# Where the tiles of a gated cross-attention and mixture-of-experts layer lie in SBUF, and the order of two VectorE statistics

**Profile.** The page is one execution under the profiler, slowest core; times in us unless marked ns, Lnnn a source line. Parts: engine busy times, 40 slices in busy tenths (PEclk is TensorE's granted clock), DMA queues, the critical chain, the costliest instruction groups (busy, mean ns, idle before and its releaser), DMA issues.

```text
span 59.6 us, 1338 instructions; the slowest of 8 cores (59.1 to 59.6 us)
## 1 busy us (share of the span) xinstructions
PE 53.1 (89%) x497; PEld 43.7 (73%) x497; DVE 31.6 (53%) x92; ACT 27.2 (46%) x66; POOL 34.2 (57%) x40
## 2 busy tenths in 40 slices
PE   2999998999999992929999999998999999999930
PEld 0435874558478862319999999978999999999920
DVE  1996366799950877642203999997403112060620
ACT  0822268501367990045990817354090826355000
POOL 3964500419999950310599999979999981000000
PEclk9999999999999999999999999999999999999999
DMA  0661179999980008996997500000000000000011
GB/s 0 171 149 25 14 198 371 146 245 294 308 251 3 0 11 212 258 258 206 290 267 173 119 25 11 5 0 0 0 0 0 0 0 0 11 0 0 0 44 44
DMA packets 2902, 6.12 MB, mean 103 GB/s; under 512 B 576, under 2 KB 1600, under 8 KB 2896
## 3 DMA queue, kind: packets, MB, share of 16 engines
q1 hardware_dynamic: 2576, 5.86, 37.7%
q10 hardware_dynamic: 288, 0.15, 0.9%
q0 software_dynamic: 32, 0.04, 0.5%
HBM read 5.91 MB, written 0.13 MB: 101 GB/s over the span
## 4 chain that ended last, share of the span: by engine, by line
PE 60%; DVE 21%; POOL 7%; issue 4%; ACT 4%
PE psum L841 18%; PE psum L653 8%; POOL exp_neg_z L244 5%; PE psum L705 4%; PE psum L711 3%; PE psum L829 3%; PE psum L830 3%; PE psum L831 3%; PE psum L730 3%; PE psum L723 3%; DVE beats L566 2%; DVE beats L576 2%; DVE psum L464 2%; ACT probT L332 2%; DVE gated_top L600 2%
## 5 line engine op out<-in xcount | busy, mean ns | idle before, releaser
L374 ACT ACTIVATE act<-psum,small 128x256 f32<-128x256 f32 x36 | 14.1, 475 | 12.6 <-PE psum L831 12.2
L841 PE MATMUL psum<-w_raw,act 128*128 128x128 f32 x144 | 17.5, 276 | 0.4 <-DVE moe L621 0.4
L841 PEld LDWEIGHTS psum<-w_raw,act 128*128 128x128 f32 x144 | 16.8, 192 | 0.6 <-DVE moe L621 0.6
L252 POOL TENSOR_TENSOR w_low<-w_raw,w_high 128x512 fp32r<-128x512 f32 x9 | 11.5, 1286 | 0.0
L621 DVE SCALAR_TENSOR_TENSOR moe<-psum,weight,moe 128x128 f32<-128x128 f32 x16 | 4.9, 346 | 12.0 <-PE psum L841 12.0
L829 PE MATMUL psum<-f_high,w_high 128*128 128x256 f32 x32 | 9.7, 303 | 0.0
L831 PE MATMUL psum<-f_low,w_high 128*128 128x256 f32 x32 | 9.0, 282 | 0.0
L830 PE MATMUL psum<-f_high,w_low 128*128 128x256 f32 x32 | 9.0, 282 | 0.0
L248 POOL CAST w_high<-w_raw 128x512 fp32r<-128x512 f32 x9 | 5.6, 625 | 5.3 <-DMA w_raw<-wffn_in 5.3
L653 PE MATMUL psum<-idle 128*128 128x512 bf16 x17 | 6.3, 543 | 1.1 <-DVE idle L396 1.1
L830 PEld LDWEIGHTS psum<-f_high,w_low 128*128 128x128 f32 x32 | 6.1, 191 | 0.0
(11 more groups left out here) (121 smaller groups left out, 77.0 us busy)
## 6 DMA issues: line engine op xcount, KB each, us to landing
w_raw<-wffn_in SPq DMA_DIRECT2D x9, 512.0 KB, 7.6
bd_rows<-bd_in SPq DMA_DIRECT2D x1, 576.0 KB, 12.2
x<-x_in SPq DMA_DIRECT2D x1, 128.0 KB, 3.0
ctxT<-ctxT_in ACTq DMA_DIRECT2D x1, 128.0 KB, 2.8
wkq<-wkq_in SPq DMA_DIRECT2D x1, 128.0 KB, 2.7
out<-moe SPq DMA_DIRECT2D x2, 64.0 KB, 1.6
wv<-wv_in SPq DMA_DIRECT2D x1, 64.0 KB, 4.2
wo<-wo_in SPq DMA_DIRECT2D x1, 64.0 KB, 4.7
```

What stands on the lines that cost most here:

```text
L252: g.tensor_tensor(w_low[:, i, :], w_raw[:, i, 0:F], w_high[:, i, :].bitcast(f32), ALU.subtract).then_inc(s_wl, 1)
L374: a.activation(act[:, n % ACT_SLOTS, :], up_psum(n), ACT.Gelu, bias=bu[:, n:n + 1]).then_inc(s_ge, 1)
L841: last = mm(y_psum(i, b), act[:, (FC * i + c) % ACT_SLOTS, seq(b)], w_raw[:, i, F + P * c:F + P * (c + 1)], start=(c == 0), stop=(c == FC ...
```

**Old kernel.**

| what | value |
|---|---|
| median of 3 runs | 61.32 us (61.17 to 61.32) |
| the profiled execution's own time | 61.36 us |
| its span on the slowest core (core 3) | 59.6 us |
| spans of the 8 cores | 59.1 to 59.6 us |
| TensorE busy | 53.1 us, 89% of the span |
| VectorE busy | 31.6 us |
| GpSimd busy | 34.2 us |
| ScalarE busy | 27.2 us |
| chain that ended last | TensorE 60%, VectorE 21%, GpSimd 7% |

**Reference program.**

```python
x = x + tanh(g_xattn[0]) * xattn(layernorm(x), ctx, ctx, mask, Wq, Wk, Wv, Wo)   # (16, 128, 128) f32
x = x + tanh(g_ffn[0]) * ffn(layernorm(x), ...)
# ffn: h = 128, F = 512, E = 8 experts, top 2
scores = sigmoid(x_flat @ gate_w.T + gate_bias)
top_scores, top_idx = top_k(scores, 2)            # divided by their sum, put into w (T, E)
a1 = gelu(einsum('th,efh->etf', x_flat, Wu) + bu)
y = einsum('etf,ehf->eth', a1, Wd) + bd
out = einsum('te,eth->th', w, y) + (gelu(x_flat @ sWu.T + sbu) @ sWd.T + sbd) * 0.1
```

**Change tried.** Eleven declarations, of the tiles `w_raw`, `w_high`, `w_low`, `f`, `f_high`, `f_low`, `act`, `ctxT`, `wkq`, `wv`, `wo`, `q_parts`, `k_parts`, `probT` and `x`, move ahead of all others, so that these tiles begin at the front of SBUF; each has a size that is a multiple of 512 bytes per partition. Before, small tiles stood ahead of them, `row_open` (4 bytes), `row` (296) and `small` (176) among them. In `norm2_stats` the aggregation of sequence 0 comes ahead of the wait for sequence 1. In `turn_o` the wait on the exponentials is kept for the first piece of each sequence alone.

```diff
@@ -61,6 +61,16 @@
             return psum[:, 512 * i + first:512 * i + first + size]
 
 
+        w_raw = sb("w_raw", [P, E1, 2 * F], f32)
+        w_high, w_low = sb("w_high", [P, E1, F], f32r), sb("w_low", [P, E1, F], f32r)
+        f = sb("f", [P, TOK], f32)
+        f_high, f_low = sb("f_high", [P, TOK], f32r), sb("f_low", [P, TOK], f32r)
+        act = sb("act", [P, ACT_SLOTS, TOK], f32)
+        ctxT, wkq, wv = sb("ctxT", [P, TOK], f32), sb("wkq", [P, 2 * D], f32), sb("wv", [P, D], f32)
+        wo = sb("wo", [P, D], f32)
+        q_parts, k_parts = sb("q_parts", [P, GROUPS, TOK], f32r), sb("k_parts", [P, GROUPS, TOK], f32r)
+        probT = sb("probT", [P, UNITS, GROUPS * P], f32)
+        x = sb("x", [P, NB, D], f32)
         identf, identb = sb("identf", [P, P], f32), sb("identb", [P, P], bf16)
         ident_strip = sb("ident_strip", [P, P // STRIPS], f32)
         spread = sb("spread", [P, 4, P], f32r)
@@ -71,39 +81,29 @@
         small = sb("small", [P, small_in.shape[1]], f32)
         bu, gate_w = small[:, 0:CH], small[:, CH:CH + E]
         bd_rows, weighed = sb("bd_rows", [P, E1, D], f32), sb("weighed", [P, NB, E1, D], f32)
-        ctxT, wkq, wv = sb("ctxT", [P, TOK], f32), sb("wkq", [P, 2 * D], f32), sb("wv", [P, D], f32)
         wk, wq = wkq[:, 0:D], wkq[:, D:]
-        wo = sb("wo", [P, D], f32)
-        w_raw = sb("w_raw", [P, E1, 2 * F], f32)
-        w_high, w_low = sb("w_high", [P, E1, F], f32r), sb("w_low", [P, E1, F], f32r)
         tanh_gates = sb("tanh_gates", [P, 2], f32)
         minus_half, e_const = sb("minus_half", [P, NB], f32), sb("e_const", [P, E], f32)
 
         idle = sb("idle", [P, P], bf16)
 
 
-        x = sb("x", [P, NB, D], f32)
         stats, mean_var = sb("stats", [P, 2 * NB, 6], f32), sb("mean_var", [P, 2 * NB, 2], f32)
         var_eps, inv_std = sb("var_eps", [P, 2 * NB], f32), sb("inv_std", [P, 2 * NB], f32)
         xn, xnT = sb("xn", [P, NB, D], f32), sb("xnT", [P, TOK], f32)
         q_high, k_high = sb("q_high", [P, TOK], f32r), sb("k_high", [P, TOK], f32r)
         q_low, k_low = sb("q_low", [P, TOK], f32r), sb("k_low", [P, TOK], f32r)
-        q_parts, k_parts = sb("q_parts", [P, GROUPS, TOK], f32r), sb("k_parts", [P, GROUPS, TOK], f32r)
         values = sb("values", [P, NB, HEADS, VC], f32)
         max_rows, max_ones = sb("max_rows", [P, GROUPS], f32), sb("max_ones", [P, GROUPS, P], f32r)
         low_rows = sb("low_rows", [P, 1], f32)
         neg_max = sb("neg_max", [P, NB, GROUPS + P], f32)
         maxT_high, maxT = sb("maxT_high", [P, NB, P], f32r), sb("maxT", [P, NB, P], f32r)
-        probT = sb("probT", [P, UNITS, GROUPS * P], f32)
         inv_sum = sb("inv_sum", [P, UNITS, QB], f32)
         oT = sb("oT", [P, NB, P], f32)
 
 
         wo_gated, x2 = sb("wo_gated", [P, D], f32), sb("x2", [P, NB, D], f32)
         xn2, centred = sb("xn2", [P, NB, D], f32), sb("centred", [P, D], f32)
-        f = sb("f", [P, TOK], f32)
-        f_high, f_low = sb("f_high", [P, TOK], f32r), sb("f_low", [P, TOK], f32r)
-        act = sb("act", [P, ACT_SLOTS, TOK], f32)
         gelu_probe = sb("gelu_probe", [P, 1], f32)
         neg_z, exp_neg_z = sb("neg_z", [P, NB, E], f32), sb("exp_neg_z", [P, NB, E], f32)
         sig_den, sig = sb("sig_den", [P, NB, E], f32), sb("sig", [P, NB, E], f32)
@@ -459,7 +459,8 @@
 
                 b, first, count = PIECES[n][0] // STRIPS, PIECES[n][0], len(PIECES[n])
                 own = turned_psum[b][:, P * (first % STRIPS):P * (first % STRIPS + count)]
-                dve.wait_ge(s_ex, UNITS - 2 if b else 1)
+                if first % STRIPS == 0:
+                    dve.wait_ge(s_ex, UNITS - 2 if b else 1)
                 dve.wait_ge(s_pv, first + count)
                 v.transpose(own, psum[:, PV_FIRST[first]:PV_FIRST[first] + P * count]).then_inc(s_ot, 1)
 
@@ -484,7 +485,6 @@
                 for b in range(NB):
                     dve.wait_ge(s_o, b + 1)
                     v.bn_stats(stats[:, NB + b, :], x2_psum[b]).then_inc(s_st, 1)
-                for b in range(NB):
                     dve.wait_ge(s_st, NB + b + 1)
                     v.bn_aggr(mean_var[:, NB + b, :], stats[:, NB + b, :]).then_inc(s_mv, 1)
                 dve.wait_ge(s_mv, 2 * NB)
```

**Effect.** Change in run time: -0.88%.

| what | before | after |
|---|---|---|
| median of 18 runs each | 61.41 us (61.17 to 62.08) | 60.92 us (60.64 to 64.55) |
| ratio after to before | | 0.9912, 95% interval 0.9885 to 0.9938 |
| span on the slowest core | 59.6 us (core 3) | 59.1 us (core 7) |
| VectorE, first turn of the outputs to `var_eps` | 19.47 to 24.59 us | 19.51 to 24.15 us |
| `var_eps` to the start of the last 32 `down` passes | 24.59 to 53.59 us | 24.15 to 53.16 us |

The kernel is 0.9% faster, about half a microsecond. The highest value after, 64.55 us, is a disturbed run that the ratio leaves out.

The account below looks back on a forecast made before the run. TensorE was taken to bound the end, working without pause from 40.45 us. Terms of 0.5 (streaming), 0.05 (aggregation), 0.03 (dropped wait) and 0.07 us (earlier matmuls) summed to 0.65 us, thus 60.65 us, range 59.9 to 61.3 us.

Parts of the forecast that it names:

- faster streaming: 48 up matmuls and 96 down passes after 40.45 us: aligned tiles save up to 1.06 us, half counted, 0.5 us.
- The rival: Streaming ignores start address, fixed extra per matmul, a tile lies worse: 61.5 us; slower by over 0.3% had chance 0.05.
- the dropped wait: Last turn of the outputs, after 0.32 us of idle issue: dropping the wait may shorten it by 0.03 us.
- the early aggregation: Road to the gate logits: aggregating sequence 0 early takes at most one of two aggregations off the chain, about 0.05 us.
- faster matmuls ahead of the gate: Attention and the first `up`: faster matmuls there give perhaps 0.07 us.
- what is saved ahead of the gate logits reaches the end: Shortening the road to the gate logits counts; matmuls saved between them and 40.45 us only lengthen TensorE's 0.35 us wait.
- Theory A: Follow-up expectation, last two transposes: a separate late PV wait delays the transpose, a carried one doesn't; about 0.45 us faster.

Follow-up runs that it names:

- queue_shifted: The kernel before with 16 waits that have long been met added ahead of the first turn_o on VectorE; 61.03 us in a single run.

**Why the prediction held, and which of its steps failed.**

The main cause, stated outright: before the change VectorE started the last transpose of the attention outputs 0.49 us after the count of PV results that it needs had reached SyncE (22.02 against 21.53 us). PV are the products of the attention probabilities with the values. The wait on that count stood in an instruction of its own, and between its end and the start of the transpose behind it 0.46 us passed, at one fixed place in VectorE's queue. The dropped waits made the transpose carry the late wait itself; it now starts 0.01 us after SyncE's load on the same count (both 21.57 us). Everything behind it, to the end of the kernel, moved forward by 0.44 us in the two traces, and by 0.48 us measured from the PV count.

- **The direction, the time and the range held.** 60.65 us was predicted with 59.9 to 61.3 us; 60.92 us was measured. But the sum was made of the wrong terms: 0.5 of its 0.65 us came from matmuls that did not get faster, and the term for the wait that did bring the gain was 0.03 us. That the total came near was luck. (61.32 - 0.65 is 60.67, not 60.65; it changes nothing.)
- **Failed: 0.5 us from faster streaming.** The prediction read the 0.012 and 0.005 us that each matmul takes over the idle bf16 matmuls as half due to start addresses off a multiple of 64 bytes. With the tiles alone moved the ratio was 0.9979 (0.9937 to 1.002), and 32 float32 passes took 3.59 us as before. The floor for the float32 passes was misread as well: they have 128 columns, and were held against 256 columns of the bf16 matmuls. (Those six start 0.216 us apart in the trace, the last taking 0.38 of their 1.46 us; that is 0.108 us for 256 columns, and the differences are 0.012 and 0.004 us.) The rival, an extra per matmul that doesn't depend on the start address, was right on that, though not in its 61.5 us. What the extra is, no run here shows.
- **Failed, in size: 0.03 us for the dropped wait.** The idle 0.32 us ahead of the last transpose was named and then priced at a tenth. With these two waits alone dropped the ratio was 0.9917 (0.9869 to 0.9964), as much as the full change (0.9912). From SyncE's load on the same count to `var_eps`, 3.06 us became 2.58.
- **Failed: 0.05 us for the early aggregation.** It was 0.00: with that edit alone the stretch stayed 0.55 us, since the first aggregation had overlapped the second statistics. Two operations in one row that lasts 0.30 us don't say how much of it lies on the chain.
- **Failed: 0.07 us from faster matmuls ahead of the gate.** There were none: the first PV matmul starts at 18.69 us before and 18.73 after, and the stretch from `var_eps` to the last 32 passes, which holds the first `up` products, is 29.0 us in both.
- **Right: what is saved ahead of the gate logits reaches the end.** The wait for the routing's first sum stayed at 0.35 us, and the end moved by as much as `var_eps` did.

How the 0.48 us divide: a separate late wait by itself costs about 0.07 us. That is what it cost at the first transpose, which starts 0.78 us after the first PV matmul with the late wait apart and 0.71 us with the wait carried. The other 0.41 us belong to one place in VectorE's queue: in the kernel before, the first and second transpose each start 0.05 us after the end of the separate wait ahead of them, the last one 0.46 us after. The place is the same when the instructions that a trace records on VectorE are counted by their order in the program, separate waits included: the 0.45 to 0.46 us lie ahead of the 60th, on all 8 cores of each of the eight kernels in which they can be seen. In the other three (the changed kernel, and those with the two waits dropped and with the first ones swapped) the 60th is the division behind the last turn, and starts 0.03 us after the end of the 59th on all 8 cores. The eight are:

- With the late wait apart (the kernel before, and it with the tiles, the aggregation, the loads or the table moved alone), the 60th is the last transpose. It starts 0.45 to 0.46 us after the end of the 59th, the wait (21.56 to 22.02 us in the kernel before).
- With 8 more instructions ahead (16 waits, which the trace records as 8 instructions, or 8 fills; 138 records on VectorE against 130), the 60th is the wait behind the first transpose. It starts 0.45 us after that transpose does (20.05 against 19.60 us, and 19.91 against 19.46), and the first two transposes take 0.98 us instead of 0.90. The last one now follows the third after 0.33 us, as in the changed kernel. The stretch of 3.06 us became 2.69 to 2.71; what is left above 2.58 goes with the later start of the second transpose, 0.52 us after the first against 0.37 in the changed kernel.
- With all waits kept and the two of the second and fourth transpose in the other order, the 60th is again the last transpose. The separate wait ahead of it is one that has long been met; the 0.46 us start at its end, 21.10 us, and only 0.05 us of them lie behind the PV count. The stretch is 2.63 us, against 2.58 with the waits dropped.

So 0.41 us were lost where a late wait held the queue just ahead of that place, 0.05 us where the wait just ahead had long been met, and no idle time is seen there in the three kernels in which the last transpose, carrying the late wait, is the 58th. SyncE's weight loads and ScalarE's table load, which ran at the same time, were each put later, and the gap of 0.32 us stayed.

On the order: in every run where the fourth transpose carried the PV wait, it followed the third after 0.80 to 0.85 us for both, or, on a core where the last PV results came late, started 0.01 us after SyncE's load on the same count. Behind a separate PV wait the first transpose started 0.05 us after that wait's end. That fits Theory A for the smaller part of the gain; what the engine does in these 0.05 us, no run shows.

On the place: the traces have a DMA packet of 8 KB, of the kind "instruction", that moves with this place on all 8 cores. With the loads put later it starts 0.65 us after the last transpose does (23.20 against 22.55 us), and with 8 more waits or fills 0.66 and 0.73 us after the wait behind the first transpose, at 20.71 and 20.63 us. In the kernel before it comes at 23.97 us, after SyncE has issued its weight loads. (Another queue's packet of 16 KB, at 21.45 us, is no candidate: it comes at much the same time, 21.25 to 21.74 us, in the changed kernel and in those with the two waits dropped or the queue shifted, where the gap is gone.) That the 0.45 us have to do with the fetch of instructions, as the expectation of `queue_shifted` supposed, is not shown: the packet comes after the delay, and no run changes the one without the other.

**What to carry to other kernels.**

When an operation has two waits, let it carry the one that ends last, and let the one long met stand ahead (0.07 us at the first transpose here, 0.43 to 0.48 us at the last); see in the built program or the trace which is which, since here the written order decided. Don't price idle time beside a separate late wait at a tenth: the timeline showed 0.32 us of it, the chain of waits 0.46 us as "issue", and 0.48 us were gained. And a gain that appears with an edit that adds or drops instructions may be due to the shift of those behind it: the same shift with empty instructions tells.

**What the runs showed of the hardware that had not been expected.**

- In eight kernels 0.45 to 0.46 us lay ahead of the 60th instruction that the trace records on VectorE, a transpose in six of them and a separate wait in two. They cost 0.41 us of time behind a late wait, and 0.05 us behind one that ended 0.40 us before the PV count came. In the three others the 60th started 0.03 us after the end of the 59th. Where no weight loads ran yet, a DMA packet of the kind "instruction" started 0.64 to 0.96 us behind the place, over the 8 cores of three runs.
- Eight one-column fills (0.17 us for all of them, overlapping) in an idle stretch of VectorE made the kernel faster by 0.6% (ratio 0.9938, 0.9901 to 0.9975), by moving later instructions on in its queue.
- A separate late wait cost 0.07 us more than a carried one at the first transpose (0.78 against 0.71 us after the first PV matmul), and 0.48 us more at the last (0.49 against 0.01 us after SyncE's load), with the same kinds of instructions.
- TensorE streamed float32 and float32r tiles at the same pace from 32 bytes off a multiple of 64 bytes as from a multiple of 64: 3.59 us for 32 passes, 0.12 us from one 256-column matmul to the next.
